# A per-head softmax sum spread by VectorE's shuffle in SBUF in place of a matmul, in a kernel whose two groups of images are interleaved by a planner

## The chip, the cores and the metric

One Trainium2 chip, one core of it. The metric is the device time of one launch in microseconds (us), the median of the runs; a profiled execution gives the trace. The engines are named as in the profile: PE is TensorE (PEld its weight loads), DVE is VectorE, ACT is ScalarE, POOL is GpSimd, SP is SyncE.

## What is computed

A batch of 64 images goes through a vision transformer (4 layers, 8 heads of 16 dimensions, 128 channels, 197 tokens), and then through a causal decayed attention, a mixture of experts (top 2 of 8), a linear attention and a second mixture of experts. The change touches the attention of the four transformer layers alone:

```
for i in range(DEPTH):
    y = layernorm(h, ln1_w[i], ln1_b[i])
    qkv = (y @ qkv_w[i] + qkv_b[i]).reshape(B, NTOK, 3, HEADS, hd)
    q, k, v = (qkv[0], qkv[1], qkv[2])      # after a transpose
    attn = jax.nn.softmax(jnp.einsum('bhnd,bhmd->bhnm', q, k) * scale, axis=-1)
    o = jnp.einsum('bhnm,bhmd->bhnd', attn, v)
    h = h + (o @ proj_w[i] + proj_b[i])
    y = layernorm(h, ln2_w[i], ln2_b[i])
    y = jax.nn.gelu(y @ fc1_w[i] + fc1_b[i], approximate=False)
    h = h + (y @ fc2_w[i] + fc2_b[i])
```

## The kernel before, in words

**Tiling.** Images go in pairs (NB = 2). Two pairs are under way at a time, group A and group B, each with its own tiles in SBUF and PSUM (names that end in A or B). A group takes 4 rounds (one pair of images through the whole network) in one pass of a loop, and the loop runs 4 times: 16 rounds for each group. A round of both groups together takes some 478 us. Channels lie on the 128 partitions, the 2 x 198 tokens of a pair on the free axis. In the attention each half of the partitions' heads is padded: a head has 32 partitions, 16 of values, one of ones.

**Order of work.** Each group's operations stand in three queues (PE, ACT, DVE) that are written out in program order by the functions `attn_ops`, `qkv_ops`, `mlp_ops` and so on. A planner, `merged`, interleaves the queues of A and B before the kernel is built. It knows each operation's latency and step from the table `TIMES`, whose third number is a favour: a tuned bias in the choice between the groups. Three more tuned constants (`YIELD`, `AHEAD`, `LOAD_COUNTS`) enter it. On the chip each engine runs its merged queue strictly in order, with semaphore waits.

**The attention of one group in one layer.** The names below are those of the planner.
- `st` k (16 of them, PE, L828 and L830): scores of one head of one image, in a PSUM bank that two `st` share in turn. `exp` k (ACT, L1050) writes the weights into one of six slots of `work`.
- `av` i (4, PE, L842): weights times values for four heads of one image. One of a head's 32 output partitions, number 16, is the sum of the weights, since `va` holds a one there.
- `o_read` i (ACT, L1055): the result from PSUM into the tile `q` in SBUF.
- `headsum` i (PE, L851): a 128x128 matrix of zeros and ones copies partition 16 of each head to the head's 32 partitions, in PSUM.
- `rsum` i (ACT, L1061 and L1063): logarithm and exponential of its negative, in place in PSUM, which gives the reciprocal.
- `o_scale` i (DVE, L1202): `q` times that.
- `proj` i (PE, L857) and `proj_add` (DVE, L1209): projection and residual.

`av` 2 and 3 write where the reciprocals of 0 and 1 stood, so they wait for `o_scale` 0 and 1.

**What stands beside it.** `qkv` has `k_read` (ACT, L1033) and `k_low` (DVE, L1173) for each of 8 heads, then for each head `smax` (PE, L804) and `max` (DVE, L1181), then `max_parts` (DVE, L1192 and L1194), `max_rows` (PE, L813) and `q_shift` (DVE, L1197), which the `st` of that layer wait for. Layer norms have `square` (ACT, L1008), `stat` (PE, L772), `rstd` (ACT, L1017 and L1019) and `scale` (DVE, L1154). The MLP has `fc1`, `gelu` and `fc2` (L864, L1067, L869) and `fc2_add` (L1209). Gelu needs another table of ACT than exponential and logarithm, so ACT loads tables to and fro.

## Time and profile before

| | |
|---|---|
| median of 3 runs | 7886.99 us (7881.01 to 7897.8) |
| the profiled execution's own time | 7885.45 us |
| its span, first to last instruction | 7883.5 us |
| PE busy | 6932.9 us (88%) |
| ACT busy | 5426.7 us (69%) |
| DVE busy | 3943.7 us (50%) |
| mean granted clock of TensorE | 0.974 |

The busy share of PE counts a matmul to its modelled end, although the next one begins before that. So where matmuls follow each other, the time that one costs is the distance between two starts, not the duration in its row. A row's "idle before" is the time in which the engine stood still ahead of the instruction, and the name behind the arrow is what ended it.

### The profile page before, as it was taken

The numbers are of one execution on the slowest core, as the hardware profiler recorded it, in microseconds if no ns is written. First come the engines' busy times: TensorE is split into PE (matmuls) and PEld (weight loads), VectorE is DVE, ScalarE is ACT, GpSimd is POOL, SyncE is SP. The second block draws the span as 40 slices with busy tenths as digits, with TensorE's granted clock in tenths as the row PEclk, the third lists the DMA queues.
The fourth block names the chain that finished last, engine by engine and source line by source line (L and its number), as shares of the span: only waits on it lengthen the run. The fifth ranks groups of instructions, "written<-read, shape, count | busy, mean of one in ns | idle before, by whom it ended". The sixth has DMA issues, their size and how long they took to land. (4 is left out here: it accounts for less than half of the span.)

```text
span 7883.5 us, 118656 instructions
## 1 busy us (share of the span) xinstructions
PE 6932.9 (88%) x42852; PEld 4807.7 (61%) x42852; DVE 3943.7 (50%) x8532; ACT 5426.7 (69%) x11316; POOL 281.2 (4%) x204
## 2 busy tenths in 40 slices
PE   4899898989889899898888989989898898988989
PEld 3656656566565666656556565665656656566665
DVE  3636456364463635546355463644635546364553
ACT  1776767677576776767757577685775757677676
POOL 1000000000000000000000000000000000000000
PEclk9999999999999999999989999999998999999999
DMA  3011020200202002020010201102010020100202
GB/s 86 1 13 15 1 27 1 25 2 1 27 1 25 2 1 27 1 25 2 9 19 1 26 1 13 15 1 26 1 19 9 1 26 1 18 10 1 27 1 26
DMA packets 115836, 105.38 MB, mean 13 GB/s; under 512 B 8020, under 2 KB 113760, under 8 KB 114624
## 3 DMA queue, kind: packets, MB, share of 16 engines
q1 hardware_dynamic: 102240, 91.19, 9.2%
q10 hardware_dynamic: 13024, 6.49, 0.4%
q8 instruction: 367, 6.01, 0.3%
q14 instruction: 205, 1.68, 0.1%
HBM read 91.17 MB, written 6.49 MB: 12 GB/s over the span
## 5 line engine op out<-in xcount | busy, mean ns | idle before, releaser
L1103 ACT ACTIVATE workA<-psA,vec 128x396 f32<-128x396 f32 x768 | 448.0, 590 | 319.6 <-PE psA L952 310.5
L975 PE MATMUL psB<-workB,w 128*128 128x396 f32 x1536 | 642.5, 501 | 0.0
L975 PE MATMUL psA<-workA,w 128*128 128x396 f32 x1536 | 642.0, 504 | 0.0
L1103 ACT ACTIVATE workB<-psB,vec 128x396 f32<-128x396 f32 x768 | 443.7, 590 | 287.4 <-PE psB L952 282.6
L1050 ACT ACTIVATE workB<-psB 99x396 f32<-99x396 f32 x1024 | 485.9, 497 | 180.5 <-PE psB L830 170.6
L1050 ACT ACTIVATE workA<-psA 99x396 f32<-99x396 f32 x1024 | 482.8, 498 | 149.8 <-PE psA L830 137.8
L828 PE MATMUL psA<-q_partsA,keysA 128*99 128x198 f32 x2048 | 487.4, 282 | 109.7 <-ACT workA L1050 62.7
L828 PE MATMUL psB<-q_partsB,keysB 128*99 128x198 f32 x2048 | 498.7, 289 | 79.3 <-ACT workB L1050 65.9
L1181 DVE TENSOR_REDUCE negmA<-psA 99x4 f32<-99x788 f32 x512 | 480.1, 973 | 12.5 <-PE psA L804 9.7
L1181 DVE TENSOR_REDUCE negmB<-psB 99x4 f32<-99x788 f32 x512 | 477.7, 973 | 10.3 <-PE psB L804 5.4
L952 PE MATMUL psA<-workA,w 128*128 128x396 f32 x1024 | 436.7, 511 | 33.6 <-ACT workA L1103 32.3
L952 PE MATMUL psB<-workB,w 128*128 128x396 f32 x1024 | 430.1, 504 | 27.4 <-ACT workB L1103 15.9
L828 PEld LDWEIGHTS psA<-q_partsA,keysA 128*99 128x99 f32 x2048 | 337.3, 165 | 164.7 <-issue 105.1
L830 PE MATMUL psA<-q_partsA,keysA 128*99 128x198 f32 x2048 | 433.5, 256 | 0.0
L830 PE MATMUL psB<-q_partsB,keysB 128*99 128x198 f32 x2048 | 433.0, 257 | 0.0
L1280 DVE SCALAR_TENSOR_TENSOR workB<-psB,vec,qB 128x396 f32<-128x396 f32 x224 | 140.7, 628 | 575.1 <-PE psB L975 573.8
L828 PEld LDWEIGHTS psB<-q_partsB,keysB 128*99 128x99 f32 x2048 | 341.0, 167 | 122.1 <-issue 103.3
L975 PEld LDWEIGHTS psA<-workA,w 128*128 128x128 f32 x1536 | 289.3, 192 | 203.4 <-issue 22.3
L975 PEld LDWEIGHTS psB<-workB,w 128*128 128x128 f32 x1536 | 284.6, 190 | 201.6 <-issue 16.6
L1173 DVE SCALAR_TENSOR_TENSOR keysA<-psA,vec,keysA 16x394 fp32r<-16x394 f32 x512 | 319.2, 623 | 157.9 <-ACT keysA L1033 130.0
L804 PE MATMUL psA<-keysA,q_partsA 128*99 128x198 f32 x2048 | 316.2, 278 | 81.4 <-DVE negmA L1181 41.4
L1173 DVE SCALAR_TENSOR_TENSOR keysB<-psB,vec,keysB 16x394 fp32r<-16x394 f32 x512 | 319.1, 623 | 136.1 <-ACT keysB L1033 126.1
(374 smaller groups left out, 15345.1 us busy)
## 6 DMA issues: line engine op xcount, KB each, us to landing
arenaA<-in_x SPq DMA_DIRECT2D x204, 189.0 KB, 9.8
arenaB<-in_x SPq DMA_DIRECT2D x204, 189.0 KB, 9.6
w<-in_m_w SPq DMA_DIRECT2D x2, 2048.0 KB
out<-workB ACTq DMA_DIRECT2D x16, 198.0 KB
out<-workA ACTq DMA_DIRECT2D x16, 198.0 KB
w<-in_m_w SPq DMA_DIRECT2D x2, 1024.0 KB
wqk<-in_w_qk SPq DMA_DIRECT2D x1, 1024.0 KB
fc<-in_w_fc SPq DMA_DIRECT2D x2, 512.0 KB
```

What stands on the lines that cost most here:

```text
L804: mm = pe.matmul(G.ps[0:TT, (i * NB + b) % 4, qt * TOK:(qt + 1) * TOK], G.q_parts[:, i // 4, b * TOK + qt * TT:b * TOK + (qt + 1) * TT], G ...
L828: pe.matmul(o, G.k_high[:, 4 * grp + j, keys_of], G.q_parts[:, grp, b * TOK:(b + 1) * TOK], start=True, stop=False)
L830: mm = pe.matmul(o, G.k_low[:, 4 * grp + j, keys_of], G.q_parts[:, 2 + grp, b * TOK:(b + 1) * TOK], start=False, stop=True)
L952: pe.matmul(bank(G, r % 2), w1[n][:, i, :], src[:, :], start=True, stop=True)\
L975: pe.matmul(bank(G, 2 + e % 2), w2[n][:, i, :], G.hid[:, i % 4, :], start=(f == 0), stop=(f == ft - 1)).then_inc(S["down"], 1)
L1050: act.activation(G.ring[0:TT, i % RING, :], G.ps[0:TT, i % 2, 0:2 * TOK], ACT.Exp, scale=HD ** -0.5).then_inc(S["exp"], 1)
L1103: act.activation(G.hid[:, i % 4, :], bank(G, r % 2), ACT.Gelu_apprx_tanh if n == 0 else ACT.Relu, bias=v("m0_b1" if n == 0 else "m1_b1", i ...
L1173: dve.scalar_tensor_tensor(out=real(G.k_low[r, i, :]), in0=real(bank(G, 2 + i // 4)[r]), scalar=v("qk_b", 4 * n + 2 + i // 4)[r], in1=real ...
L1181: dve.tensor_reduce(G.negm[:, i], src, X, ALU.max, negate=True).then_inc(S["max"], 1)
L1280: dve.scalar_tensor_tensor(out=G.acc if i == 0 else G.sq, in0=bank(G, 2 + i % 2), scalar=v("m0_b2" if n == 0 else "m1_b2", i), in1=G.cb[:, ...
```

## The change

The matmul `headsum` and its matrix go. In its place DVE runs a stream shuffle, `o_sum`, which copies partition 16 of each 32 (HD = 16) to all 32 partitions, from `q` into `z`, both in SBUF. Logarithm and exponential work in `z` in place, and `o_scale` reads `z` as its second operand. `av` 2 and 3 now wait for `o_read` 0 and 1 only. `z` has room for two images, so `o_sum` 2 and 3 wait for `o_scale` 0 and 1.

```
-        "attn": {..., "headsum": (0.501, 0.3, -4343.4),
+        "attn": {..., "o_sum": (0.379, 0.276, -4885.1),
...
-    def headsum(i):
-        dn[i] = add("pe", "headsum", i, dn[i])
+    def o_sum(i):
+        dn[i] = add("dve", "o_sum", i, dn[i])
...
-            av.append(add("pe", "av", (k - 5) // 4, e[k - 2], *on[:1] if k == 13 else []))
+            av.append(add("pe", "av", (k - 5) // 4, e[k - 2], *o[:1] if k == 13 else []))
...
-YIELD = 0.061
-AHEAD = -57.2
-LOAD_COUNTS = 0.021
+YIELD = 0.035
+AHEAD = -16.9
+LOAD_COUNTS = 0.431
...
                             if grp > 0:
-                                pe.wait_ge(S["o_norm"], at["o_norm"] + b + 1)
+                                pe.wait_ge(S["o"], at["o"] + b + 1)
...
-                        elif op == "headsum":
-
-                            grp, b = divmod(i, NB)
-                            pe.wait_ge(S["o"], at["o"] + i + 1)
-                            pe.matmul(piece(G, 2, b, grp), headsum[:, :], G.o[:, grp, image(b)],
-                                      start=True, stop=True).then_inc(S["sum_psum"], 1)
...
-                            t = piece(G, 2, b, grp)
-                            act.wait_ge(S["sum_psum"], at["sum_psum"] + i + 1)
+                            t = G.z[:, image(i % 2)]
+                            act.wait_ge(S["o_sum"], at["o_sum"] + i + 1)
                             act.activation(t, t, ACT.Ln).then_inc(S["log"], 1)
                             act.wait_ge(S["log"], at["log"] + i + 1)
                             act.activation(t, t, ACT.Exp, scale=-1.0).then_inc(S["rsum"], 1)
...
+                        elif op == "o_sum":
+
+                            grp, b = divmod(i, NB)
+                            dve.wait_ge(S["o"], at["o"] + i + 1)
+                            if i >= 2:
+                                dve.wait_ge(S["o_norm"], at["o_norm"] + i - 1)
+                            dve.stream_shuffle(G.z[:, image(b)], G.o[:, grp, image(b)], [HD] * 32)\
+                                .then_inc(S["o_sum"], 1)
...
-                            dve.tensor_tensor(G.o[:, grp, image(b)], G.o[:, grp, image(b)], piece(G, 2, b, grp),
+                            dve.tensor_tensor(G.o[:, grp, image(b)], G.o[:, grp, image(b)], G.z[:, image(b)],
                                               ALU.mult).then_inc(S["o_norm"], 1)
```

All favours in `TIMES` are new too, so the merged order changes throughout the program. The order has 147 table loads of ACT in one pass of the loop before the change and 143 after it, where the loop runs four times.

On PE, at the end of group A's attention in a layer, while group B's `smax` run beside it, the queue before the change is this (L851 is `headsum`, L842 `av` 3, L857 `proj`, L804 `smax`, L772 `stat`):

```order
L851 MATMUL psA<-qA,headsum 128x198
L842 MATMUL psA<-workA,vaA 32x198 x8
L857 MATMUL psA<-qA,wp 128x198 x2
L851 MATMUL psA<-qA,headsum 128x198
L857 MATMUL psA<-qA,wp 128x198
L804 MATMUL psB<-keysB,q_partsB 99x198 x8
L857 MATMUL psA<-qA,wp 128x198
L772 MATMUL psA<-workA,meanm 128x198
```

At the same place the queue after the change has these rows (L825 and L827 are `st` 15, L839 is `av` 3, L848 `proj`, L769 `stat`, L801 `smax`):

```order
L825 MATMUL psA<-q_partsA,keysA 99x198
L827 MATMUL psA<-q_partsA,keysA 99x198
L839 MATMUL psA<-workA,vaA 32x198 x8
L848 MATMUL psA<-qA,wp 128x198 x4
L769 MATMUL psA<-workA,meanm 128x198 x2
L801 MATMUL psB<-keysB,q_partsB 99x198 x8
```

Both `headsum` are gone: `av` 3 stands right behind `st` 15, and the four `proj` in one row ahead of the next two `smax`.

On DVE, while one group's attention runs beside the other's `max`, the queue before the change is this (L1181 is `max`, L1202 `o_scale`, L1192 and L1194 `max_parts`, L1197 `q_shift`):

```order
L1181 TENSOR_REDUCE negmA<-psA 99x4 x3
L1202 TENSOR_TENSOR qB<-qB,psB 128x198
L1181 TENSOR_REDUCE negmA<-psA 99x4 x3
L1202 TENSOR_TENSOR qB<-qB,psB 128x198
L1181 TENSOR_REDUCE negmA<-psA 99x4 x2
L1192 CAST mtA<-negmA 99x32
L1194 TENSOR_TENSOR mtA<-negmA,mtA 99x32
L1202 TENSOR_TENSOR qB<-qB,psB 128x198
L1197 SCALAR_TENSOR_TENSOR q_partsA<-qA,halves,psA 128x396 x2
```

After the change it is this at that place (L1195 is the shuffle, L1171 `max`, L1200 `o_scale`, L1182 and L1184 `max_parts`, L1187 `q_shift`):

```order
L1195 STREAM_SHUFFLE zB<-qB 128x198
L1171 TENSOR_REDUCE negmA<-psA 99x4 x4
L1200 TENSOR_TENSOR qB<-qB,zB 128x198
L1171 TENSOR_REDUCE negmA<-psA 99x4 x2
L1195 STREAM_SHUFFLE zB<-qB 128x198
L1171 TENSOR_REDUCE negmA<-psA 99x4
L1200 TENSOR_TENSOR qB<-qB,zB 128x198
L1182 CAST mtA<-negmA 99x32
L1184 TENSOR_TENSOR mtA<-negmA,mtA 99x32
L1195 STREAM_SHUFFLE zB<-qB 128x198
L1200 TENSOR_TENSOR qB<-qB,zB 128x198
L1187 SCALAR_TENSOR_TENSOR q_partsA<-qA,halves,psA 128x396 x2
```

Two shuffles stand among the eight `max`, and a third between `max_parts` and `q_shift`.

On DVE, while group A ends its attention and runs its MLP beside group B's `max`, the queue before the change is this (L1209 is first `proj_add`, then `fc2_add`; L1154 is the layer norm's `scale`):

```order
L1173 SCALAR_TENSOR_TENSOR keysB<-psB,vec,keysB 16x2x197
L1181 TENSOR_REDUCE negmB<-psB 99x4
L1202 TENSOR_TENSOR qA<-qA,psA 128x198
L1209 SCALAR_TENSOR_TENSOR hA<-psA,vec,hA 128x197
L1181 TENSOR_REDUCE negmB<-psB 99x4
L1209 SCALAR_TENSOR_TENSOR hA<-psA,vec,hA 128x197
L1181 TENSOR_REDUCE negmB<-psB 99x4 x2
L1154 TENSOR_TENSOR zA<-hA,psA 128x198 x2
L1181 TENSOR_REDUCE negmB<-psB 99x4 x4
L1209 SCALAR_TENSOR_TENSOR hA<-psA,vec,hA 128x197 x2
```

After the change it is this (L1163 is `k_low`, L1171 `max`, L1207 `proj_add` and `fc2_add`, L1144 `scale`):

```order
L1200 TENSOR_TENSOR qA<-qA,zA 128x198
L1207 SCALAR_TENSOR_TENSOR hA<-psA,vec,hA 128x197
L1163 SCALAR_TENSOR_TENSOR keysB<-psB,vec,keysB 16x2x197
L1207 SCALAR_TENSOR_TENSOR hA<-psA,vec,hA 128x197
L1163 SCALAR_TENSOR_TENSOR keysB<-psB,vec,keysB 16x2x197
L1171 TENSOR_REDUCE negmB<-psB 99x4
L1144 TENSOR_TENSOR zA<-hA,psA 128x198
L1171 TENSOR_REDUCE negmB<-psB 99x4
L1144 TENSOR_TENSOR zA<-hA,psA 128x198
L1171 TENSOR_REDUCE negmB<-psB 99x4 x4
L1207 SCALAR_TENSOR_TENSOR hA<-psA,vec,hA 128x197 x2
L1171 TENSOR_REDUCE negmB<-psB 99x4 x2
```

`o_scale` and `proj_add` have moved ahead of the first `max`, and `fc2_add` ahead of the last two; two `k_low` that were done earlier now stand here.

## Rows read from the trace of the kernel before

**Rows 1.** The page's first part: busy time, share of the span and instructions.

```profile
PE 6932.9 (88%) x42852; PEld 4807.7 (61%) x42852; DVE 3943.7 (50%) x8532; ACT 5426.7 (69%) x11316; POOL 281.2 (4%) x204
```

**Rows 2.** Stretches of one round: start:end and length, busy of PE, PEld, DVE, ACT, POOL, clock.

```profile
6897.61:7375.35 477.74, 429.43 (x2668) 297.10 (x2669) 243.59 (x530) 340.69 (x708) 17.32 (x12) 0.98 0.09 12
7047.57:7109.20 61.63, 52.74 (x448) 41.45 (x449) 39.97 (x72) 49.14 (x116) 0.00 (x0) 1.00 0.01 1
7227.00:7300.00 73.00, 69.33 (x224) 39.58 (x224) 19.68 (x55) 51.02 (x82) 0.00 (x0) 0.98 0.00 0
```

**Rows 3.** The same columns for four stretches inside the layer pair 7047.57 to 7109.20.

```profile
7058.27:7070.03 11.76, 10.95 (x122) 8.95 (x115) 10.66 (x16) 6.30 (x17) 0.00 (x0) 1.00 0.01 1
7070.03:7083.32 13.29, 11.88 (x107) 10.05 (x105) 3.41 (x9) 12.77 (x31) 0.00 (x0) 1.00 0.01 1
7083.32:7095.24 11.92, 10.38 (x85) 7.45 (x84) 7.26 (x14) 11.23 (x26) 0.00 (x0) 1.00 0.00 1
7095.24:7109.20 13.96, 10.59 (x73) 8.30 (x72) 12.47 (x22) 9.14 (x22) 0.00 (x0) 1.00 0.00 1
```

**Rows 4.** The chain that ended last, 7047 to 7110: a piece's start and us.

```profile
7058.94 0.53 PE psA L851 x2
...
7082.58 0.53 PE psB L851 x2
```

**Rows 5.** The timeline of PE in the layer pair: start, us, instruction, idle before.

```profile
7058.88 0.60 PE L851 MATMUL psA<-qA,headsum 128*128 128x198 f32 x2
7059.18 0.67 PE L804 MATMUL psB<-keysB,q_partsB 128*99 128x198 f32 x4
...
7067.05 0.60 PE L851 MATMUL psA<-qA,headsum 128*128 128x198 f32 x2 [0.81 <-ACT qA L1055]
7067.58 0.88 PE L842 MATMUL psA<-workA,vaA 99*32 99x198 f32 x16
...
7082.51 0.60 PE L851 MATMUL psB<-qB,headsum 128*128 128x198 f32 x2
7082.81 0.39 PE L828 MATMUL psB<-q_partsB,keysB 128*99 128x198 f32 x1
...
7108.13 0.34 PE L828 MATMUL psA<-q_partsA,keysA 128*99 128x198 f32 x1 [1.08 <-DVE q_partsA L1197]
```

**Rows 6.** The timeline of ACT at the end of group A's attention.

```profile
7066.27 0.50 ACT L1050 ACTIVATE workA<-psA 99x396 f32<-99x396 f32 x1 [0.25 <-PE psA L830]
...
7070.03 0.32 ACT L1061 ACTIVATE psA<-psA 128x198 f32<-128x198 f32 x1 [1.17 <-PE psA L851]
```

**Rows 7.** The timeline of DVE in the first stretch of rows 3.

```profile
7062.06 2.74 DVE L1181 TENSOR_REDUCE negmB<-psB 99x4 f32<-99x788 f32 x3
...
7068.40 0.36 DVE L1202 TENSOR_TENSOR qA<-qA,psA 128x198 f32<-128x198 f32 x1 [0.77 <-ACT psA L1063]
```

**Rows 8.** Groups by line and shape: count, busy us, mean ns of one, idle before.

```profile
L999 ACT ACT_TABLE_LOAD x296 | 379.8, 1283 | 5.2
L1173 DVE SCALAR_TENSOR_TENSOR keysB<-psB,vec,keysB 16x394 fp32r<-16x394 f32 x512 | 319.1, 623 | 136.1 <-ACT keysB L1033 126.1
L851 PE MATMUL psB<-qB,headsum 128*128 128x198 f32 x512 | 150.6, 376 | 83.6 <-ACT qB L1055 83.2
L851 PE MATMUL psA<-qA,headsum 128*128 128x198 f32 x512 | 143.9, 363 | 44.8 <-ACT qA L1055 44.8
L1008 ACT ACTIVATE workA<-hA 128x198 f32<-128x198 f32 x288 | 100.7, 365 | 206.2 <-DVE hA L1146 142.6 <-DVE hA L1209 60.3
L1202 DVE TENSOR_TENSOR qA<-qA,psA 128x198 f32<-128x198 f32 x256 | 92.1, 360 | 194.3 <-ACT psA L1063 192.1
L1061 ACT ACTIVATE psA<-psA 128x198 f32<-128x198 f32 x256 | 84.1, 329 | 71.5 <-PE psA L851 70.4
L1162 DVE CAST q_partsA<-qA 128x396 fp32r<-128x396 f32 x128 | 56.5, 441 | 49.8 <-ACT qA L1023 44.8
L1192 DVE CAST mtB<-negmB 99x32 bf16<-99x32 f32 x64 | 15.2, 237 | 1.8
```

More of the change, by code:

```diff
@@ L134 @@
-    "retention": {"av": (1.509, 1.347, -1774.1), "exp": (0.742, 0.642, -2130), "max": (0.56, 0.486, 1565.3),
-        "max_parts": (0.388, 0.328, 21.2), "o_scale": (1.168, 1.093, 69.6), "probsum": (1.506, 1.344,
-        3814.7), "q_read": (0.501, 0.381, -1378.3), "q_round": (0.367, 0.307, 934.5), "qk": (0.829,
-        0.665, -5550.8), "rsum": (1.017, 0.914, 4153.1), "smax": (0.511, 0.35, -1657.1), "st": (1.461,
-        1.298, -234), "v": (1.037, 0.873, -1525.4), "v_read": (0.597, 0.494, 5958.9)},
@@ L139 @@
-    "tower_out": {"tower_out": (0.689, 0.629, 2258.8)},
+    "attn": {"av": (0.88, 0.81, 2796.6), "exp": (0.494, 0.381, -2342.2), "o_sum": (0.379, 0.276, -4885.1),
+        "o_read": (0.336, 0.215, -3156.9), "o_scale": (0.351, 0.268, -3021.5), "proj": (0.5, 0.338,
+        -4398.5), "proj_add": (0.417, 0.333, -4678), "rsum": (0.766, 0.667, 1750.9), "st": (0.539,
+        0.422, -6358.1)},
+    "conv": {"conv": (5.494, 5.315, -3524.9), "conv_h": (0.362, 0.302, -9394.5)},
+    "linear": {"av": (0.88, 0.81, 3263.7), "decay": (1.037, 0.954, -9598.8), "floor": (0.57, 0.487, -7826.4),
+        "k_scale": (0.565, 0.505, -2345.8), "norm": (0.831, 0.668, 4671.5), "o_read": (0.481, 0.381,
+        -1095.2), "proj": (0.829, 0.665, -3851), "proj_add": (0.56, 0.483, -4652.3), "q_scale": (0.559,
+        0.499, -1632.5), "qk": (0.932, 0.769, -4635.8), "qk_square": (0.501, 0.401, 2296.9), "rnorm":
+        (1.181, 1.096, -3957.8), "st": (0.915, 0.771, -608), "v": (1.037, 0.873, -4749.1), "v_read":
+        (0.597, 0.497, 5719.8)},
@@ new lines @@
+    "moe0_out": {"affine": (0.704, 0.608, 1473.6), "out_add": (0.571, 0.511, 98.2), "rstd": (1.081, 0.994,
+        -1903.5), "scale": (0.557, 0.497, -927.2), "square": (0.532, 0.439, -435.9), "stat": (0.828,
+        0.665, 2393), "sum_z": (0.57, 0.51, -7720.5)},
+    "moe1_out": {"out_add": (0.563, 0.503, -1822), "out_read": (0.597, 0.497, -2835.4), "out_turn": (0.6, 0.436,
+        6078)},
+    "qkv": {"k_low": (0.62, 0.648, -6144), "k_read": (0.58, 0.605, -3297.3), "max": (0.969, 0.886, -4793.8),
+        "max_parts": (0.564, 0.392, -3515.9), "max_rows": (0.519, 0.355, -1383.1), "q_read": (0.591,
+        0.473, -3534.1), "q_shift": (0.619, 0.537, -4177.5), "q_split": (1.025, 0.944, 4323.2), "qk":
+        (0.828, 0.665, -4990.6), "smax": (0.584, 0.432, 4831.5), "v": (1.036, 0.792, 6969.6), "v_read":
+        (0.597, 0.622, 4682.8)},
@@ new lines @@
+    "retention": {"av": (1.509, 1.347, -700.8), "exp": (0.742, 0.642, 1417.7), "max": (0.56, 0.486, 2510),
+        "max_parts": (0.388, 0.328, 583.8), "o_scale": (1.168, 1.093, 2463.6), "probsum": (1.506, 1.344,
+        6179), "q_read": (0.501, 0.381, 2207.9), "q_round": (0.367, 0.307, 3271.4), "qk": (0.829, 0.665,
+        -4665.5), "rsum": (1.017, 0.914, 6608.8), "smax": (0.511, 0.35, -2114.2), "st": (1.461, 1.298,
+        -764.9), "v": (1.037, 0.873, -1119.8), "v_read": (0.597, 0.494, 9066.2)},
@@ L188, in attn_ops @@
 def attn_ops(add, last, n):
[L189 removed]
+    e, av, o, dn, on = [], [], [], [], []
     def o_read(i):
[L192 to L195 removed]
+        o.append(add("act", "o_read", i, av[i]))
+        dn.append(o[i])
+    def o_sum(i):
+        dn[i] = add("dve", "o_sum", i, dn[i])
     def o_scale(i):
         on.append(add("dve", "o_scale", i, add("act", "rsum", i, dn[i])))
[L201 removed]
+    beside = {7: (o_read, 0), 9: (o_sum, 0), 10: (o_scale, 0), 11: (o_read, 1), 12: (o_sum, 1),
               13: (o_scale, 1), 15: (o_read, 2)}
@@ L214, in attn_ops @@
     p = [add("pe", "proj", i, on[i], e[-2]) for i in range(2)]
-    headsum(3)
+    o_sum(3)
     o_scale(3)
@@ L460, in tower_kernel @@
         ones = sb("ones", [D, D])
-        headsum = sb("headsum", [D, D])
         expertb = sb("expertb", [D, E, D], BF16)
```

64 lines of the change are left out of this document (19 added, 45 removed).

## The prediction, made before the changed kernel ran

> **What bounds the kernel now.** I read the page's first part first: PE is busy for 88% of the span, ACT for 69%, DVE for 50% [rows 1]. That names PE as the engine to relieve, but it is a mean over stages. So I cut one steady round (from one first convolution of group B to the next, 477.74 us, PE busy 429.43) into stretches [rows 2]. The reader is to see two kinds. In the mixtures of experts PE is full: 69.33 of 73.00 us, 95%. In the transformer layers, where both groups pass one layer in 61.63 us, PE is busy 52.74 us (86%), ACT 49.14 and DVE 39.97: nobody is full.
>
> I then cut that layer pair again [rows 3]. From 7058.27 to 7070.03, with A in its attention and B in its `max`, PE (10.95 of 11.76) and DVE (10.66) are both nearly full. From 7070.03 to 7095.24, with B in its attention and A in its MLP and projections, ACT is full: 12.77 + 11.23 of 25.21 us. From 7095.24 on, with B in its MLP and A in its `max`, DVE is (12.47 of 13.96). So the pair is bound by three engines in turn. The chain of waits agrees: it goes through `headsum` pieces five times in this pair (the first and last are shown), four of A's and one of B's [rows 4], and otherwise through ACT and `max`.
>
> The sum is made for 48 layer pairs (16 rounds, three whole ones in each; the fourth is spread over the ends of the tower beside other stages), plus what lies outside, against the profiled execution's own 7885.45 us (span 7883.5), which is 0.02% below the median of the runs, 7886.99.
>
> **Removed from PE.** There are 512 `headsum` (the 1024 matmul rows are two passes of each [rows 8]). Where PE has work behind it, one costs the distance to the next start: 7058.88 to 7059.18 and 7082.51 to 7082.81, both 0.30 us [rows 5]. Three of the five on the chain are of this kind: 0.90 us a pair. The fourth is dearer: PE stood 0.81 us for `o_read`, ran the `headsum` from 7067.05 and began `av` 3 at 7067.58 [rows 5], though the last exponential that `av` 3 needs had ended at 7066.27 + 0.50 = 7066.77 [rows 6]. With a handover of 0.04 us (the 0.04 by which `headsum` followed its `o_read`, an estimate) `av` 3 could begin at 7066.81: 0.77 us gained. The fifth, `headsum` 3, is on the chain as a step to `rsum`; its logarithm waited 1.17 us [rows 6] for a `headsum` queued behind two `proj`. The shuffle in its place takes its own 0.36 us, behind whatever DVE has in hand. I count that as nothing, between a gain of 0.8 (the wait gone, less the shuffle) and a loss of 0.4 (the shuffle's own time). Sum: 1.67 us a pair. Behind the waiting `headsum` stood `av` 3 and the `proj`; what is late next is the last exponential itself.
>
> **Added to DVE.** The trace has no shuffle. From below its cost is bounded by the cast, 441 ns for 396 columns [rows 8], so hardly over 0.26 us for 198. From above, a `tensor_tensor` of 198 columns takes 360 ns, and if each shuffle also brings a small instruction that sets its pattern, the 99x32 cast gives that a bound of 237 ns: 0.60 us. I take 0.36, the row of the same columns that does as little. A shuffle costs nothing where DVE is idle, and DVE is idle for much of the stretch that ACT bounds. It costs its full time where DVE runs without a gap, as in the `max` (three in 2.74 us with none between [rows 7]). There the new order puts two of them: -0.72 us a pair. The third stands between `max_parts` and `q_shift`, where DVE waited 0.77 us for `o_scale` 2 anyway [rows 7]; this wait covers it. If that cover is gone, it costs 0.36 more.
>
> The Trainium skill ("VectorE: DVE Perf Modes", section "The perf-mode tier table") has `STREAM_SHUFFLE` in the one-element-per-cycle tier only, while fp32 copies reach two. By it the shuffle goes with the `tensor_tensor` row, 0.36 us; were it to go at the cast's pace, 0.26, the sum would be 2 x 0.10 x 48 = 10 us better.
>
> **Added to ACT.** Logarithm and exponential move from PSUM to SBUF. A `square` of 198 columns that reads and writes SBUF takes 365 ns, the logarithm in PSUM 329 [rows 8]. So 0.037 us more each, 16 in a pair, 0.6 us; half of them fall where ACT is full: -0.3 us. Nothing (if it is the function and not the place) and the whole 0.6 are the ends.
>
> **The order.** Three things move. `o_scale` 3 and `proj_add` no longer stand behind a `max` of some 0.91 us (three take 2.74 [rows 7]). The `st` that waited 1.08 us for `q_shift` [rows 5] now stand behind the other group's `qk` and `v`. Together they give at most 2.0 us. Against this, two more `k_low` (623 ns each [rows 8]) and a shuffle lie in the stretch that DVE bounds: at most -1.6 us. I take +0.4, a little above the middle, because the `max` are no longer ahead of the group that is behind.
>
> A pair: 1.67 - 0.72 - 0.3 + 0.4 = 1.05 us; 48 of them, 50 us.
>
> **Outside.** A quarter of the `headsum`, 128, lie in the first and last layers, beside convolution, retention and experts, where PE is nearly full: 128 x 0.30 = 38 us. The order has 4 table loads fewer in each of 4 loop passes, 16 x 1.283 us [rows 8] = 20 us of ACT, of which I count half, since PE and not ACT is full in the experts: 10 us.
>
> Sum: 50 + 38 + 10 = 98 us; 7885.45 - 98 = **7787 us**, 1.2% less.
>
> **Rivals.**
> - *PE bounds everything* (0.20). Every `headsum` gives its 0.30 (154 us), half of the 128.4 us that PE stood before them [rows 8] comes back (64), the tables give 20 and the order 1.0 a pair (48); less 1.02 x 48 = 49 for DVE and ACT: 237 us, 7648 us. For it: 429 of 477.74 us of a round are PE's. Against it: PE has 14% to spare in the very layers that hold the `headsum`.
> - *Nothing measurable* (0.08). Four shuffles of a pair (1.44 us) come onto the path, and ACT's whole 0.6: 1.67 + 0.4 - 1.44 - 0.6 is 0.03 us a pair, and DVE eats most of the 38 us outside too: some 7875 us. For it: two of the three stretches are already bound by DVE.
> - *DVE's queue becomes the path: slower* (0.17). Shuffles wait for ACT at the head of an in-order queue, with `max` and `q_shift` behind them, and the other group's `st` behind these. If all eight of a pair count at 0.36 us: 1.67 + 0.4 - 2.88 - 0.6 = -1.4 us, 68 us lost less the 48 outside: 7905. With 0.60 us each -3.3 us, 7997. In the middle 7945. It decides once shuffles cost the path 2.8 us a pair where I count 0.72. Against it: half of the shuffles run where DVE is busy 10.67 of 25.21 us [rows 3].
>
> **How the numbers follow.** My case has 0.55. Its own range: the order's ends (-1.6 and +2.0 in place of 0.4) move 48 pairs by +96 and -77, so 7710 to 7883. To hold 8 in 10 I go to the rival of PE at the low end, 7650, and to the mild form of the slower one, 7905: about 1 in 10 lies outside on each side. Faster by over 0.2% (16 us, about what a measurement of this kernel can tell from no change): my case, PE's, and a little of the third, 0.76. Within 0.2%: 0.07. Slower: 0.17.
>
> **What would show it.** In the changed trace a layer pair should take 60 to 61 us in place of 61.63, with PE busy near 50 and DVE near 43. The shuffle's row should say 0.36 us, the logarithm's some 0.37. `av` 3 should follow the last exponential at once. I am wrong if the pair is no shorter, if waits of `max` or `q_shift` on ACT appear behind a shuffle, or if the shuffle takes 0.5 us or more. The reordered favours are the least sure part: they move every stage, and I priced two places.

## The result

The changed kernel is slower: 8013.77 us median (8008.36 to 8031.83, 4 runs) against 7884.14 for the kernel before on the same chip, a ratio of 1.0167 with a 95% interval of [1.0155, 1.0180]. The forecast was 7787 us and faster. The slower rival ("DVE's queue becomes the path", 7905 to 7997) had 0.17 and ended short of the time measured.

The page's first part, of the changed kernel, as [rows 1] of before:

```profile
PE 6812.2 (85%) x41828; PEld 4686.8 (59%) x41828; DVE 4148.5 (52%) x9556; ACT 5443.6 (68%) x11300; POOL 281.1 (4%) x204
```

TensorE lost 120.7 us of busy time and VectorE gained 204.8. Yet the span grew from 7883.5 to 8006.7 us. The time is in idle PE, and the windows say where. These are one round, one layer pair in it, and three stretches that the forecast never looked at (columns as in [rows 2]):

```profile
7016.26:7504.56 488.30, 423.22 (x2605) 289.67 (x2605) 256.27 (x594) 340.12 (x706) 17.40 (x12) 0.97 0.09 11
7103.78:7165.67 61.89, 50.28 (x432) 38.99 (x432) 42.74 (x88) 49.69 (x115) 0.00 (x0) 1.00 0.01 1
7046.00:7056.00 10.00, 9.48 (x39) 8.53 (x38) 4.65 (x8) 0.97 (x2) 0.00 (x0) 0.54 0.07 20
7066.00:7076.00 10.00, 8.65 (x60) 6.08 (x59) 6.30 (x11) 7.89 (x16) 4.05 (x5) 0.85 0.01 2
7446.00:7456.00 10.00, 9.04 (x22) 5.05 (x23) 5.01 (x29) 5.91 (x13) 0.00 (x0) 0.66 1.16 123
```

Against [rows 2] the pair has PE busy 50.28 for 52.74, DVE 42.74 for 39.97, ACT 49.69 for 49.14: each engine's own time moved as the forecast said. But the pair takes 61.89 us for 61.63, where 60 to 61 were forecast. The round takes 488.30 for 477.74. The three pairs of the round hold 1.7 of these 10.6 us (187.3 for 185.6, by the starts of A's scores); the rest lies outside of them. The rounds are not alike: the two in the middle of a pass of the loop grew by 10 to 16 us, the first by 7 to 17, and the last one shrank by 5 to 6. On the mean the span grew by 7.7 us a round.

Outside the pairs the two groups now run closer together: A's first convolution starts 33.1 us behind B's (46.9 before, both read from the starts of the convolutions on PE's timeline). In the 10 us from 7046 ACT is busy for 0.97 us and the mean granted clock is 0.54, so mostly at the lower of its two levels, 1.2 GHz. Beside A's first convolution ACT was as idle before; what is new is the lower clock, 0.54 for 0.75:

```profile
6944.00:6954.00 10.00, 10.00 (x45) 7.57 (x35) 0.36 (x1) 1.26 (x3) 0.00 (x0) 0.75 0.08 22
```

The groups that hold the change (lines have moved; compare [rows 8]):

```profile
L1195 DVE STREAM_SHUFFLE zB<-qB 128x198 f32<-128x198 f32 x256 | 97.2, 380 | 2.4
L1195 DVE STREAM_SHUFFLE zA<-qA 128x198 f32<-128x198 f32 x256 | 96.6, 377 | 1.7
...
L1051 ACT ACTIVATE zA<-zA 128x198 f32<-128x198 f32 x256 | 94.6, 369 | 16.5 <-DVE zA L1195 13.3
...
L1051 ACT ACTIVATE zB<-zB 128x198 f32<-128x198 f32 x256 | 94.4, 369 | 155.0 <-DVE zB L1195 153.5
```

The shuffle takes 0.38 us, the logarithm in SBUF 0.369 for 0.329. Both were forecast. What was not is the last column of the last row: ScalarE stood 153.5 us for group B's shuffles. Before, the logarithms of A and B together stood 111.5 us, nearly all of it for the `headsum` (71.5 of it A's, [rows 8]); now they stand 171.5.

VectorE waits too. Ahead of each shuffle it loads the shuffle's pattern, and this small instruction carries the wait for ScalarE's copy. VectorE stood 131.5 us there:

```profile
L1195 DVE LOAD_MASK_SELECT zB<-qB x256 | 3.4, 13 | 0.8 <-ACT qB L1046 0.8
L1195 DVE LOAD_MASK_SELECT zA<-qA x256 | 3.1, 12 | 130.7 <-ACT qA L1046 129.8
```

PE's timeline in the pair shows what took the place of the waits before `headsum` (L1041 is `exp`, on ACT):

```profile
7112.39 0.88 PE L839 MATMUL psA<-workA,vaA 99*32 99x198 f32 x16 [0.94 <-issue]
...
7115.91 0.57 PE L848 MATMUL psA<-qA,wp 128*128 128x198 f32 x2 [1.05 <-DVE qA L1200]
...
7127.41 0.53 PE L810 MATMUL psB<-identb,mtB 99*128 99x99 bf16 x8 [1.36 <-DVE mtB L1184]
...
7153.22 0.57 PE L848 MATMUL psB<-qB,wp 128*128 128x198 f32 x2 [0.61 <-DVE qB L1200]
```

```profile
7111.42 0.87 ACT L1041 ACTIVATE workA<-psA 99x396 f32<-99x396 f32 x2
```

The last exponential that `av` 3 needs ended at 7111.42 + 0.87 = 7112.29, and `av` 3 began at 7112.39. So the 0.94 us are the wait for the exponential, and `av` 3 follows it by 0.10 us, where it followed by 0.81 before: this gain came as forecast. The projections wait 1.05 and 0.61 us for `o_scale`, at the end of the chain copy, shuffle, logarithm, exponential, multiplication, and `max_rows` waits 1.36 us for DVE.

### The profile page after: what moved, and what is told of

It reads as the page before. It is cut to its first block and busy times, and to the rows that moved or that the text cites. A ratio compares the mean times of both kernels' runs of the same rounds, so it can differ in the third digit from the quotient of the medians.

```text
span 8006.7 us, 117871 instructions
## 1 busy us (share of the span) xinstructions
PE 6812.2 (85%) x41828; PEld 4686.8 (59%) x41828; DVE 4148.5 (52%) x9556; ACT 5443.6 (68%) x11300; POOL 281.1 (4%) x204
## 5 line engine op out<-in xcount | busy, mean ns | idle before, releaser
L825 PE MATMUL psA<-q_partsA,keysA 128*99 128x198 f32 x2048 | 521.9, 295 | 136.0 <-ACT workA L1041 107.2
L1041 ACT ACTIVATE workB<-psB 99x396 f32<-99x396 f32 x1024 | 480.3, 494 | 225.4 <-PE psB L827 212.9
L825 PE MATMUL psB<-q_partsB,keysB 128*99 128x198 f32 x2048 | 461.8, 268 | 108.3 <-ACT workB L1041 101.5
L1041 ACT ACTIVATE workA<-psA 99x396 f32<-99x396 f32 x1024 | 491.9, 497 | 48.9 <-PE psA L827 42.1
L1171 DVE TENSOR_REDUCE negmB<-psB 99x4 f32<-99x788 f32 x512 | 482.3, 972 | 22.5 <-PE psB L801 13.8
L1171 DVE TENSOR_REDUCE negmA<-psA 99x4 f32<-99x788 f32 x512 | 479.4, 972 | 17.4 <-PE psA L801 11.3
L825 PEld LDWEIGHTS psA<-q_partsA,keysA 128*99 128x99 f32 x2048 | 337.2, 165 | 239.5 <-issue 182.0
L827 PE MATMUL psA<-q_partsA,keysA 128*99 128x198 f32 x2048 | 440.4, 255 | 0.0
L827 PE MATMUL psB<-q_partsB,keysB 128*99 128x198 f32 x2048 | 439.6, 257 | 0.0
L825 PEld LDWEIGHTS psB<-q_partsB,keysB 128*99 128x99 f32 x2048 | 340.6, 166 | 157.9 <-issue 150.0
L801 PE MATMUL psB<-keysB,q_partsB 128*99 128x198 f32 x2048 | 347.9, 299 | 87.4 <-DVE negmB L1171 50.6
L1163 DVE SCALAR_TENSOR_TENSOR keysA<-psA,vec,keysA 16x394 fp32r<-16x394 f32 x512 | 319.6, 624 | 192.8 <-ACT keysA L1024 177.8
L1278 DVE SCALAR_TENSOR_TENSOR workA<-psA,vec,qA 128x396 f32<-128x396 f32 x224 | 140.8, 629 | 457.3 <-PE psA L966 455.0
```

The lines of the kernel that those rows point to most:

```text
L801: mm = pe.matmul(G.ps[0:TT, (i * NB + b) % 4, qt * TOK:(qt + 1) * TOK], G.q_parts[:, i // 4, b * TOK + qt * TT:b * TOK + (qt + 1) * TT], G ...
L825: pe.matmul(o, G.k_high[:, 4 * grp + j, keys_of], G.q_parts[:, grp, b * TOK:(b + 1) * TOK], start=True, stop=False)
L827: mm = pe.matmul(o, G.k_low[:, 4 * grp + j, keys_of], G.q_parts[:, 2 + grp, b * TOK:(b + 1) * TOK], start=False, stop=True)
L1041: act.activation(G.ring[0:TT, i % RING, :], G.ps[0:TT, i % 2, 0:2 * TOK], ACT.Exp, scale=HD ** -0.5).then_inc(S["exp"], 1)
L1163: dve.scalar_tensor_tensor(out=real(G.k_low[r, i, :]), in0=real(bank(G, 2 + i // 4)[r]), scalar=v("qk_b", 4 * n + 2 + i // 4)[r], in1=real ...
L1171: dve.tensor_reduce(G.negm[:, i], src, X, ALU.max, negate=True).then_inc(S["max"], 1)
```

## The experiments

Two things changed at once: the way of the sums, and the order of everything (every favour in the table and three constants). The first theory, T1, was that the operation is a small gain and the new order the loss; its rival, R, that the operation itself is the loss. In all tables and texts below "the old order" is the order of before, with each shuffle where its `headsum` stood. There are 512 shuffles in a run, 256 for each group. Two of my expectations (d and h) count only one group's, 256 and 97 us; by the shuffle's row it was twice that, 194 us. The expectation of b counts 384 `headsum`, those of the layer pairs; 512 went back. That of h takes d's cost as 163 us, the difference of two medians from different chips; by the ratios it is 142.

**One part alone.** a: the operation in the old order. b: the `headsum` in the new order.

```
 a, from the changed code with before's table, attn_ops and constants; b is the mirror of it
     ORDER = merged(OPS)
+    ORDER = [(g, ("dve", "o_sum") + op[2:] if op[1] == "headsum" else op) for g, op in ORDER]
```

> Edit: the changed code (shuffles on VectorE, logarithm and exponential in SBUF), but every instruction where the order of before has it: the table of times and favours, the list of attention operations and the three constants are those of before, and each headsum entry of TensorE becomes the shuffle at the same place on VectorE. Theory T1 (the operation is a small gain, the planner's new order is the loss): 7800 to 7880 us, at or below the kernel before; forecast 7840, from the forecast's gain of 1.05 us for a layer pair less the third that the queues may take. Rival R (the operation itself is the loss, as VectorE's and ScalarE's queues grow by 2.77 and 0.55 us in a layer pair): 7950 us or more, about the changed kernel's 8014.

Measured 7949.84 us, ratio 1.0063 [1.0049, 1.0077]: at the lower edge of R's range.

> Edit: the code of before (headsum on TensorE, logarithm and exponential in PSUM), every instruction where the changed kernel's order has it; each shuffle entry of VectorE becomes the headsum on TensorE. Theory T1 (the order is the loss): 8010 to 8120 us, as slow as the changed kernel or slower, since 384 matmuls are back on TensorE in an order that was not made for them. Rival R (the operation is the loss): 7880 to 7950 us, near the kernel before.

Measured 8252.68 us, 1.0444 [1.0428, 1.0460], above both ranges. The two theories fall as they were put. The operation costs 0.63% in the old order, so it is no gain, but that is less than half of the loss. And it gains in the new one: 4.44% with `headsum`, 1.67% with the shuffle. The new order suits the shuffle far better than the `headsum`, and is still worse than the old order with either. A part of b's loss is that its `av` 2 and 3 wait for `o_scale` again, in an order planned without that wait. From a to the changed kernel the order costs 1.04%, 82 us.

**Planned anew with parts of the old numbers.** c has before's favours and constants; q the new favours and the old `AHEAD`; p is the kernel before with the new `AHEAD`.

```
 c, the changed code
+    each favour and YIELD, AHEAD, LOAD_COUNTS as before; o_sum takes the favour of headsum
 q, the changed code
-AHEAD = -16.9
+AHEAD = -57.2
 p, the kernel before
-AHEAD = -57.2
+AHEAD = -16.9
```

> Edit: the changed code, planned anew with the favours and the three constants of before (the shuffle takes the favour of the headsum), so that the planner itself places the shuffles but has the tastes of before; group A's convolution starts 28 TensorE operations behind group B's. Theory T1 in its narrow form (the new numbers of the table are the loss): 7850 to 7950 us. Rival T1b (any newly planned order loses, since the table was fitted to the trace of one order and the groups' distance is what matters): 8000 us or more, with idle time around the convolutions. Rival R: 7950 to 8050 us, within one per cent of the changed kernel, as the operation is in it.

Measured 8179.15 us, 1.0351 [1.0335, 1.0367]: in the range of rival T1b, that any newly planned order loses.

> Edit: the changed kernel with one constant of the planner, AHEAD, at the old value (-57.2 for -16.9), everything else as changed: group A's convolution stands 57 TensorE operations behind group B's and no longer 29 (65 in before). Theory D (the new order loses by the groups' smaller distance, which puts A's convolution beside B's first attention maxima, and A's first projections and the experts into low clock): 7930 to 7980 us. Rival (the distance is not the cause, another order is just another order): 8000 to 8150 us.

Measured 8175.25 us, 1.0351 [1.0336, 1.0367], above both ranges.

> Edit: the kernel before with that one constant at the new value (-16.9 for -57.2), so that A's convolution stands 28 TensorE operations behind B's; headsum on TensorE as before. Theory D: 7950 to 8050 us, slower than before by the 10.6 us a round that the changed kernel lost outside the layer pairs or more. Rival: 7890 within 30 us.

Measured 7958.67 us, 1.0076 [1.0060, 1.0091]. In p the smaller distance of the groups, 31.3 us, comes with a loss of 0.76%, in theory D's range. (The constant is the one edit, but the whole merged order follows it: ScalarE has 72 instructions fewer.) But q, where A's first attention starts 46 us behind B's again (44 in before, 19.5 in the changed kernel), is slower than the changed kernel by 1.8%. So restoring the distance does not restore the time, and D is not enough to explain the changed kernel. What the three share is that numbers fitted together were mixed, and each mixture lost; that the mixing is the reason is an argument and not shown. Which favours make the 82 us is not settled.

**TensorE's queue kept whole.** The clock gave the next theory. Windows of 3 us in the same attention stage, of a and, in the second fence, of before:

```profile
6598.00:6601.00 3.00, 1.62 (x20) 1.50 (x24) 1.36 (x5) 2.92 (x9) 0.00 (x0) 1.00 0.00 0
6601.00:6604.00 3.00, 2.03 (x22) 1.12 (x13) 2.41 (x7) 2.85 (x7) 0.00 (x0) 1.00 0.00 0
6604.00:6607.00 3.00, 1.97 (x10) 1.85 (x11) 2.94 (x5) 0.92 (x3) 0.00 (x0) 0.69 0.00 0
```

```profile
6551.00:6554.00 3.00, 1.90 (x24) 1.41 (x26) 1.37 (x3) 2.89 (x8) 0.00 (x0) 1.00 0.00 0
6554.00:6557.00 3.00, 2.57 (x24) 1.69 (x16) 2.31 (x5) 2.37 (x7) 0.00 (x0) 1.00 0.00 0
6557.00:6560.00 3.00, 2.46 (x16) 1.57 (x14) 2.97 (x6) 0.88 (x3) 0.00 (x0) 1.00 0.00 0
```

In a, PE was busy 1.62 and 2.03 of 3 us and then ran at a granted clock of 0.69; before, with 1.90 and 2.57 us busy, it stayed at 1.00. Theory C: the matmuls taken away leave gaps, the clock falls behind them, and that eats the gain. e and f put a matmul of constants, which nobody reads, at each place of the `headsum` (e) or of the shuffle (f).

```
+                        elif op == "filler":
+                            grp, b = divmod(i, NB)
+                            pe.wait_ge(S["o"], at["o"] + i + 1)
+                            pe.matmul(piece(G, 2, b, grp), ones[:, :], fc1[:, 0, 0:TOK], start=True, stop=True)
```

> Edit: the shuffle in the old order (a_shuffle_old_order), with a matmul put back at each place where the headsum stood: same size and same wait for the copied values, but its operands are constants and nothing reads its result. TensorE has again the queue of before; the softmax sums still go over VectorE. Theory C (taking the matmul away leaves TensorE less busy inside the attention, its granted clock falls there to the lower level, and that makes a gain a loss): the low-clock stretches inside the attention go, granted clock of the span 0.970 or more, 7870 to 7910 us, at least 40 us under the 7950 of a_shuffle_old_order. Rival Q (the longer queues of VectorE and ScalarE are the loss, by waits alone): 7950 to 8000 us, the filler adding its time to the same waits.

Measured 7991.9 us, 1.0129 [1.0114, 1.0145], granted clock of the span 0.965 for 0.957 in a. The time is in rival Q's range.

> Edit: the changed kernel, with the same unread matmul of constants at each place where the shuffle stands in the merged order (waits for the copied values, as the headsum did). Beside b_headsum_new_order it has the same TensorE queue, and only the way of the sums differs. Theory C: the clock rises from 0.966 towards 0.975, 7940 to 8010 us. Rival Q (waits alone): the filler waits for the copies in front of other matmuls, 8040 to 8150 us with the clock as it is.

Measured 8107.63 us, 1.0279 [1.0263, 1.0294], also in Q's range, with a clock of 0.963. In f the filler did not raise the clock (0.966 in the changed kernel), so f tests only what the matmuls cost. In e it did. Here is a round of e and, under it, of a:

```profile
6546.68:7029.03 482.35, 429.86 (x2670) 296.46 (x2669) 253.13 (x595) 342.76 (x708) 17.28 (x12) 0.98 0.09 11
```

```profile
6506.91:6988.18 481.27, 425.04 (x2606) 292.30 (x2605) 253.61 (x595) 343.04 (x708) 17.38 (x12) 0.96 0.09 11
```

The filler brought this round's clock back to 0.98, as before, and the kernel got slower all the same. So theory C falls as it was put: keeping the clock up with matmuls does not pay. What e gives is a price: taking 512 matmuls out of PE's queue in the old order is worth 1.0129 to 1.0063, 0.66% or 52 us (a difference of two ratios is good to about 0.2%, 16 us). And with PE's queue as before, sending the sums over VectorE costs 1.29%. f over the changed kernel says the same of the matmuls in the new order: 1.1%.

Two things limit these prices. First, the 52 us are net of the clock. Span times the share of the clock that was not granted is 205 us in before, 280 in e and 341 in a; an estimate, and the most that the lower level can have cost, as if PE were the limit all the time. Between e and a that is 61 us, about as much as is missing from the forecast gain. Second, the sign of the way over VectorE hangs on the order. b and f have the same TensorE queue, one with `headsum`, one with filler and shuffle, and f is the faster by 1.65%: in the new order sending the sums over VectorE gains some 130 us. In b the logarithms stood 297 us, in f 171.6.

**The place of the two functions, and the price of a shuffle.** g has the shuffle write the PSUM piece, so that logarithm and exponential run in PSUM again; the waits around that piece are those of before. h (old order) and d (new order) issue every shuffle twice.

```
 g
-                            dve.stream_shuffle(G.z[:, image(b)], G.o[:, grp, image(b)], [HD] * 32)\
+                            dve.stream_shuffle(piece(G, 2, b, grp), G.o[:, grp, image(b)], [HD] * 32)\
 h, d: one line more ahead of it
+                            dve.stream_shuffle(G.dump[:, i % 2 * TOK:(i % 2 + 1) * TOK], G.o[:, grp, image(b)], [HD] * 32)
```

> Edit: the shuffle in the old order, but it writes the PSUM piece that the headsum wrote, so that logarithm and exponential again run in PSUM; the waits around that piece are those of before. Priced apart: the place of ScalarE's two functions (0.037 and 0.049 us more in SBUF for each of 16 in a layer pair, 0.7 us of ScalarE). If ScalarE's length is on the path as the forecast had it (0.3 us for a layer pair, some 15 to 30 us in all): 7920 to 7935 us, under a_shuffle_old_order's 7950. If it isn't: 7950 within 8 us.

Measured 7933.75 us, 1.0058 [1.0044, 1.0072]: 0.05% under a, which the intervals don't tell from nothing. (The medians differ by 16 us, but so do the chips: the kernel before took 7888.92 on this one and 7898.18 on that of a.)

> Edit: the shuffle in the old order, every shuffle issued twice, the first into a tile that nothing reads (256 more instructions of 0.38 us, 97 us). It prices a shuffle in the old order, as d_after_shuffle_twice did in the new (163 us, 1.7 times its busy time). Rival Q (waits alone): 0.5 to 1 of the 97 us, 8000 to 8045 us, and the granted clock as in a_shuffle_old_order, 0.957. Theory C: more waits, so more low clock: 8045 to 8100 us and a clock under 0.955.

Measured 8057.38 us, 1.0216 [1.0200, 1.0231], granted clock 0.954 for 0.957 in a: both in theory C's range, though with twice the busy time that the range was made for.

> Edit: the changed kernel, with every shuffle issued twice, the first into a tile that nothing reads (256 more VectorE instructions of 0.38 us, 97 us of busy time). It prices a shuffle on the path in the new order. Theory T1 (VectorE's queue has room): at most 0.3 of that is on the path, 8014 to 8045 us. Rival R (VectorE's queue sets the end in the layer pairs): 0.7 or more of it, 8080 to 8115 us.

Measured 8177.52 us, 1.0347 [1.0331, 1.0363], above both ranges. A second shuffle ahead of each real one costs 1.53% (121 us) in the old order and 1.80% (142 us) in the new, for 194 us by the shuffle's row: 0.62 and 0.73 of it reach the end. (VectorE's busy time rose by only 142 and 135 us, as overlapping instructions count once.) An engine at 52% looks as if it had room. It has little for an instruction that the logarithm waits behind.

**Where it stands in VectorE's queue.** With PE's queues equal, e and before can be laid over each other. At group B's first attention of a round, beside A's first projections, ACT of e shows this:

```profile
7047.27 0.34 ACT L1051 ACTIVATE qB<-psB 128x198 f32<-128x198 f32 x1
...
7053.36 0.50 ACT L1046 ACTIVATE workB<-psB 99x396 f32<-99x396 f32 x1
7055.91 0.37 ACT L1056 ACTIVATE zB<-zB 128x198 f32<-128x198 f32 x1 [2.05 <-DVE zB L1200]
```

VectorE of e, and PE of e, at that place:

```profile
7053.54 1.93 DVE L1168 SCALAR_TENSOR_TENSOR keysA<-psA,vec,keysA 16x394 fp32r<-16x394 f32 x3 [1.67 <-POOL keysA L1340]
7055.40 0.00 DVE L1200 LOAD_MASK_SELECT zB<-qB  x1
7055.50 0.38 DVE L1200 STREAM_SHUFFLE zB<-qB 128x198 f32<-128x198 f32 x1
```

```profile
7057.35 0.60 PE L848 MATMUL psB<-fc,ones 128*128 128x198 f32 x2 [2.77 <-ACT qB L1051]
...
7058.25 1.39 PE L840 MATMUL psB<-workB,vaB 99*32 99x198 f32 x16
```

And ACT of before at the same place:

```profile
6480.41 0.34 ACT L1055 ACTIVATE qB<-psB 128x198 f32<-128x198 f32 x1
...
6486.48 0.50 ACT L1050 ACTIVATE workB<-psB 99x396 f32<-99x396 f32 x1
6486.88 0.33 ACT L1061 ACTIVATE psB<-psB 128x198 f32<-128x198 f32 x1
```

The copy was there at 7047.61. The shuffle ran at 7055.50, 7.9 us later, behind three `k_low` of the other group, which themselves waited 1.67 us for POOL. ScalarE, in order too, stood 2.05 us at its logarithm with B's exponentials behind it, and PE 2.77 us behind these. After it the same `av` takes 1.39 us where it takes 0.88 at full clock [rows 5]. Before, the `headsum` was in PE's queue, and the logarithm found its sum ready. Laying the starts of PE's matmuls of a round over those of before puts some 4.8 us of each round there in e (a: 2.4). So i and j move every shuffle right behind its copy (j with PSUM as g), k, n and r only the four of this place (k from a, n from g, r from e), and m every one of the changed kernel. The condition `early` is that of k, n and r; in i, j and m it is always true.

```
+    def early(g, op):
+        return g == 1 and op[6] == 0
+    sums = [iter([op for g, op in ORDER if g == k and op[1] == "o_sum" and early(g, op)]) for k in range(NG)]
+    ORDER = [(g, new) for g, op in ORDER if op[1] != "o_sum" or not early(g, op)
+             for new in ([op, next(sums[g])] if op[1] == "o_read" and op[5] == "attn" and early(g, op) else [op])]
```

> Edit: the shuffle in the old order, but each shuffle stands in VectorE's queue right behind the place of the copy (o_read) that it reads, and no longer where the headsum stood. All other instructions keep their order. In the trace of e_old_order_filler a shuffle stood 7.9 us behind its copy, after three k_low of the other group, and ScalarE's logarithm waited 2.05 us for it, TensorE 2.77 us. Theory V (the loss of the old order is the shuffle's place in VectorE's queue): 7850 to 7910 us, at least 40 under a_shuffle_old_order's 7950. Rival (the chain itself or VectorE's added 97 us costs, wherever the shuffle stands): 7935 to 7965 us; and if VectorE now stands still for copies in front of the other group's work, 7970 or more.

Measured 7974.87 us, 1.0100 [1.0084, 1.0115], in the range given for VectorE standing still for copies.

> Edit: as i_old_order_shuffle_early, and the shuffle writes the PSUM piece as in g_shuffle_to_psum, with ScalarE's functions in PSUM. Theory V: 7840 to 7900 us, 0 to 15 under i_old_order_shuffle_early, since it takes 0.7 us of ScalarE out of each layer pair. It is the candidate to be faster than both kernels. Rival: 7920 to 7950 us, as g_shuffle_to_psum.

Measured 7954.2 us, 1.0071 [1.0057, 1.0084], above both ranges.

> Edit: the shuffle in the old order, and only the four shuffles of group B's first attention of a round (beside group A's k_low) stand right behind their copies; all others where the headsum stood. Aligned traces put 2.4 us of each round of a_shuffle_old_order at that place and 0.6 when the shuffles came early. Theory P (that place is the cause): 1.9 us for each of 16 rounds, 30 us off, 7915 to 7930 us. Rival (the time is lost again behind it, as after every early shuffle): 7945 to 7960 us.

Measured 7933.3 us, 1.0046 [1.0033, 1.0060], between the two ranges.

> Edit: as k_one_place_early, with the shuffle into PSUM as in g_shuffle_to_psum. Theory P: 7895 to 7925 us, the best of the kernels with a shuffle, and no better than the kernel before. Rival: 7930 to 7945 us.

Measured 7930.53 us, 1.0041 [1.0027, 1.0054], at the edge of the rival's range.

> Edit: e_old_order_filler (TensorE's queue of before, with fillers) with the same four shuffles early. Theory P: what that place took in it, 2.4 to 5 us a round by the aligned traces, comes back, 40 to 80 us: 7915 to 7955 us. Rival: 7980 us or more.

Measured 7976.98 us, 1.0104 [1.0089, 1.0120], 3 us below the rival's range.

> Edit: the changed kernel with every shuffle right behind its copy in the merged order. If the shuffle's place in VectorE's queue costs in the new order: 7960 to 8000 us. If the planner placed it well, VectorE now stands still for copies ahead of the maxima, as everywhere but at one place of the old order: 8020 to 8060 us.

Measured 8042.77 us, 1.0186 [1.0170, 1.0202], in the second range.

Theory V falls: forward everywhere is worse (i against a +0.37%, m against the changed kernel +0.19%, at the edge of what the intervals tell). By the aligned starts i is 2.8 us ahead of a behind B's first attention, level with it 150 us later, and 1.3 to 2.0 us behind at the round's end. VectorE stood 283 us for copies ahead of its pattern loads in i, 52 in a.

Theory P, its narrow form, has its direction: k gains 0.17% on a, n 0.17% on g, r 0.25% on e. Each alone is at the edge of its intervals, the three together speak for it, and none reached P's range. The gains of k and r (13 and 20 us) are about half of what the aligned traces promised or less. The traces show why: the place is mended and the time is lost again behind it. Here are three stretches of a round of e (30 us from 60 us into the round, 30 from 150, 60 from 270) and, in the second fence, the same of r:

```profile
7046.80:7076.80 30.00, 25.15 (x168) 19.32 (x168) 20.69 (x41) 19.88 (x46) 6.48 (x6) 0.83 0.00 1
7136.80:7166.80 30.00, 24.69 (x229) 19.47 (x227) 22.82 (x47) 21.16 (x48) 0.00 (x0) 1.00 0.01 1
7256.80:7316.80 60.00, 51.50 (x347) 37.61 (x346) 26.17 (x82) 49.39 (x105) 0.00 (x0) 1.00 0.00 1
```

```profile
7034.90:7064.90 30.00, 24.66 (x187) 18.20 (x186) 22.21 (x45) 23.33 (x54) 6.50 (x6) 1.00 0.00 1
7124.90:7154.90 30.00, 26.55 (x240) 21.08 (x244) 20.12 (x42) 21.77 (x52) 0.00 (x0) 0.94 0.01 1
7244.90:7304.90 60.00, 52.15 (x331) 37.55 (x330) 23.10 (x78) 47.22 (x100) 0.00 (x0) 0.94 0.00 1
```

r is 3.7 us ahead of e behind the mended place, where its clock is 1.00 for 0.83. Later its clock falls where that of e doesn't, and 330 us into the round it is 0.3 us ahead. k against a is the same: 2.3 us ahead behind the place, level 30 us later. What gain r has left comes mostly from the first and last rounds of a pass. The logarithm's waits went down by more than the time did. Here are group B's logarithms in a and, under it, in k:

```profile
L1051 ACT ACTIVATE zB<-zB 128x198 f32<-128x198 f32 x256 | 94.3, 368 | 70.3 <-DVE zB L1195 66.7
```

```profile
L1058 ACT ACTIVATE zB<-zB 128x198 f32<-128x198 f32 x256 | 94.3, 368 | 36.6 <-DVE zB L1202 32.7
```

33.7 us of waiting went, and 13 us of time. And these waits alone don't measure the cost: in i the logarithms of both groups stood 58.5 us, less than the 111.5 of before, and i is 1.00% slower. n, the best kernel whose sums go by the shuffle, is still 0.41% slower than the kernel before. No version beat it.

**Occupied time or chain.** The last two kernels are the kernel before with its `headsum`, and a shuffle that nobody needs beside it.

```
+    ORDER = [(g, new) for g, op in ORDER
+             for new in ([op, ("dve", "dead") + op[2:]] if op[1] == "headsum" else [op])]
...
+                        elif op == "dead":
+                            grp, b = divmod(i, NB)
+                            dve.wait_ge(S["o"], at["o"] + i + 1)
+                            dve.stream_shuffle(G.dump[:, i % 2 * TOK:(i % 2 + 1) * TOK], G.o[:, grp, image(b)], [16] * 32)
```

t has `dve.wait_ge(S["o_norm"], at["o_norm"] + max(i - 1, 0))` for the wait, and `fc1[:, 0, 0:TOK]` for the source.

> Edit: the kernel before, headsum and all, with a shuffle into a tile that nothing reads at each place where a_shuffle_old_order has its own; it waits for the copy as the real one does. VectorE has the queue and the waits of e_old_order_filler, and the softmax sums still go over TensorE. Theory Q (VectorE's queue is the cost): 7960 to 8000 us, as e_old_order_filler (1.3% over before). Rival L (the longer chain through two queues is the cost: the logarithm must wait for the shuffle): 7890 to 7925 us.

Measured 7922.58 us, 1.0037 [1.0023, 1.0050], in rival L's range.

> Edit: as s_before_dead_shuffle, but the unneeded shuffle reads constants and waits only for multiplications long done, so it adds 0.38 us of VectorE and no wait. If occupied time is the cost: as s within 0.2%. If the wait for the copy, with the other group's work behind it, is: near the kernel before, 7890 to 7920 us.

Measured 7923.09 us, 1.0038 [1.0024, 1.0052]. The shuffle's own time costs 0.38%, 30 us for 194 us by its row. Its wait for the copy costs nothing on top in this order (s equals t). The other 0.92%, 73 us, come in only when the logarithm depends on it (e against s). That is the longer chain: the sum waits for its turn in VectorE's queue, and what hangs on it is ScalarE's queue with the exponentials behind. A part of the 73 us can be the lower clock that follows such waits: the share not granted, times the span, is 230 us in s and 280 in e, an estimate of at most 50 us more. No run separates the two. e against s also holds the functions in SBUF, and the waits on the tile `z`, which g doesn't have.

## Why the forecast was wrong

The loss of 1.67% is 132 us of 7890. By the experiments, against the forecast's terms (each measured one to about 16 us). The table is one way of adding it up, through the old order; by way of the new order (b, f, the changed kernel) the terms are +4.44% for the order, -1.65% for the sums over VectorE and -1.1% for `headsum` off PE.

| term | forecast | measured | from |
|---|---|---|---|
| `headsum` off PE | -118 us | -52 | a against e |
| the shuffle's time on VectorE | +35 | +30 | t |
| the sum's way through VectorE's queue | 0 | +73, with the next | e against s |
| logarithm and exponential in SBUF | +14 | +4 and +23 | a against g, i against j |
| order | -19, and -10 for table loads | +82 | the changed kernel against a |

- **"What bounds the kernel now"** held as far as it went: the pair is bound by three engines in turn, and busy times moved as said.
- **"Removed from PE"** is the first miss, in size: 52 us came of 118. The part on `av` 3 came as forecast (0.10 us behind the last exponential, for 0.81). Its 0.30 us for each pass-through `headsum` was the time to the next start. What ate the rest is open between two: where ACT or DVE ends the wait that comes next, PE only arrives there earlier; and the clock fell, from 0.965 in e to 0.957 in a, at most 61 us. The forecast has the clock nowhere.
- **"Added to DVE"**: the duration (0.36 forecast, 0.38 measured) was right, and the price of the occupied time came out near (35 and 30 us), though it was measured in the old order. The Trainium skill ("VectorE: DVE Perf Modes", section "The perf-mode tier table") puts the shuffle in the one-element-per-cycle tier; the row agrees, 0.377 to 0.380 us, close to the `tensor_tensor` and not to the cast. The step that failed is the sentence "A shuffle costs nothing where DVE is idle". It asks whether VectorE's other work is delayed. The cost is on the side of those who wait for the shuffle: it stands behind what VectorE's queue holds ahead of it, idle or not, and with it stand the logarithm and ScalarE's exponentials. In the layer pair of the changed kernel ScalarE waits 1.58 us for one. That was 73 us in the old order, the clock behind it included, and the forecast had none. In the new order, which was made for the shuffle, this way costs less than the `headsum`'s (f is 1.65% under b).
- **"Added to ACT"**: durations right (0.369 for an estimated 0.365); the 14 us lie between what two pairs of kernels show, 4 and 23, neither of which is clear of them.
- **"The order"** is the largest miss, in sign: +82 us for -29. The forecast put a gain of 0.4 us a pair on a few places and called this "the least sure part". The pair grew by 0.26 us, which was the forecast's own sign of being wrong. Outside of the pairs, where the forecast had looked at `headsum` and table loads alone, a round lost most of its time, in part at A's first convolution, with a clock of 0.54 for 0.75. The 16 table loads went as forecast and could not show.
- **The slower rival** had the right direction, and its mechanism is neither shown nor refuted. It has `max` and `q_shift` stand behind shuffles that wait for ScalarE. In the old order such waits are short (58 us in s) and cost nothing; there it is the logarithm behind the shuffle that costs. But in the changed kernel VectorE stood 131.5 us in such waits, and no dead shuffle was tried in the new order. Its decisive point, eight shuffles on the path, is nearer to h and d (0.62 and 0.73 of each) than the two that I counted.

Open stays which of the favours make the order's 82 us, how much of that is the 131.5 us that VectorE stands for copies, and what part of every term is the clock. In e against s 4.1 us of each round lie at B's first attention by the aligned starts and some 1.2 us behind it, but mending the place gave 20 us, since the rest was lost again.

## What to carry to other kernels

Price an operation that changes engine from both sides: what it delays in its new queue, and how long those who need it wait while it stands there. In the old order the second was more than twice the first, and an engine half idle gave no cover, as the wait is for its turn; in an order planned for it the same way was a gain. So such a price belongs to one order of work. A wait that is mended at one place can come back at the next: look for it there before counting the gain. A dead copy of the operation, a filler in its old place and the same order replayed split such a change into terms in four runs; where a planner's table changes too, the replay in the old order comes first, since the new table moved more time than the operation did.
